# Mixture attention's beginning in another order, with scores in accumulator banks

## What was changed

- The four score tiles of the first pair are written to the four accumulator banks and no longer to the ring.
- TensorE does two filler matmuls after `project1(0)`, then the scores, the one-hot transposes, `value(0)`, `choose(1)`, `value(1)`; `choose(2)`, `choose(3)`, `choose(0)` follow one by one ahead of the next values.
- ScalarE loads the table of exponentials ahead of `project1(0)`, and evacuates both forms of the one-hots, bf16 and the rows for the store; before, VectorE evacuated the rows. Its exponentials and its splits of pieces 13 to 15 are spread between the masks.
- VectorE reads `value(0)` between the scores, and `weights1(0, i)` comes behind later values.
- The DMA queue stores the one-hot rows after the load of piece 15 (before: of piece 17), and loads masks 4 to 7, then piece 16, then masks 8 to 11, then piece 17. The low part of piece 16 is made at e = 5 rather than at e = 2.

```diff
+IN_ACC = {("score1", 0, i): i for i in range(4)}
+RING_TILES = [t for t in PSUM_TILES if t[0] not in IN_ACC]
+TILE_NO = {name: i for i, (name, _) in enumerate(RING_TILES)}
+FILL_NO = {name: i for i, (name, _) in enumerate(PSUM_TILES)}
...
+read_behind(("score1", 0, 3), ("val", 0, 1))
+read_behind(("score1", 0, 2), ("val", 0, 1))
...
-SPLITS1 = {-1: {2: (16,), 6: (17,)}, 0: {1: (18,), 3: (19,), 5: (20,), 7: (21,)},
+SPLITS1 = {-1: {5: (16,), 6: (17,)}, 0: {1: (18,), 3: (19,), 5: (20,), 7: (21,)},
...
         def bank(*name):
+            if name in IN_ACC:
+                return four[IN_ACC[name]]
             return ring[TILE_NO[name] % RING]
...
-                if n == 15 + RAW - 1:
-                    sp.wait_ge(dve_evac, evacuated("onehot_t", 1))
+                if n == 15:
+                    sp.wait_ge(act_evac, evacuated("onehot_t", 1))
                     sp.dma_start(onehot_hbm[:, :], onehot_rows).then_inc(rows_written, 16)
                     sp.wait_ge(rows_written, 16)
-                    for j in range(FROM_PE, MASKS):
+                    for j in range(FROM_PE, E0):
+                        load_mask(j)
+                elif n == 16:
+                    for j in range(E0, MASKS):
                         load_mask(j)
...
             project1(0)
+            keep_busy(2)
             for small in range(2):
                 score1(0, small)
-            value(0)
             pe.wait_ge(onehot_done, 1)
             for hf in range(2):
                 p = open_tile("onehot_t", hf)
...
                 last.then_inc(tiles_filled, 1)
+            value(0)
             pe.wait_ge(onehot_bf_done, 2)
-            for j in range(3):
-                choose(j)
+            choose(1)
             value(1)
...
                             pe.wait_ge(wo_added, 2)
+                            pe.wait_ge(dve_evac, evacuated("score1", 0, 3))
...
-                    if c < 0 and e == 0:
-                        choose(3)
+                    if c < 0 and e < 3:
+                        choose((2, 3, 0)[e])
...
+            nc.scalar.preload_act_table_set("exp_and_others")
             project1(0)
             split(12)
-            split(13)
-            for i in range(4):
-                exponential(0, i)
-            split(14)
             for hf in range(2):
                 act.wait_ge(tiles_filled, filled("onehot_t", hf))
-                A(onehot_t[0:64, hf * HT:(hf + 1) * HT], bank("onehot_t", hf)[0:64, 0:HT],
-                  ACT.Copy).then_inc(onehot_bf_done, 1)
-            for j in range(3):
-                choose(j)
-            split(15)
+                p = bank("onehot_t", hf)[0:64, 0:HT]
+                A(onehot_t[0:64, hf * HT:(hf + 1) * HT], p, ACT.Copy).then_inc(onehot_bf_done, 1)
+                A(onehot_rows[:, hf * HT:(hf + 1) * HT], p, ACT.Copy).then_inc(act_evac, 1)
+            exponential(0, 0)
+            choose(1)
+            exponential(0, 1)
+            split(13)
             for c in range(-1, C1):
                 for e in range(E0):
-                    if c < 0 and e == 0:
-                        choose(3)
+                    if c < 0 and e < 3:
+                        choose((2, 3, 0)[e])
+                    if c < 0 and 1 <= e < 3:
+                        exponential(0, e + 1)
+                        split(e + 13)
...
-                    if c < 0 and e < 4 or 0 <= c < C1 - 1 and 2 <= e < 6:
-                        weight1(c + 1, e if c < 0 else e - 2)
+                    if c < C1 - 1 and 2 <= e < 6:
+                        weight1(c + 1, e - 2)
...
-            for i in range(4):
-                score1(0, i)
+            score1(0, 0)
+            score1(0, 1)
             value(0)
-            for hf in range(2):
-                dve.wait_ge(tiles_filled, filled("onehot_t", hf))
-                dve.wait_ge(onehot_bf_done, hf + 1)
-                V.tensor_copy(onehot_rows[:, hf * HT:(hf + 1) * HT],
-                              bank("onehot_t", hf)[0:64, 0:HT]).then_inc(dve_evac, 1)
-            for i in range(4):
-                weights1(0, i)
+            score1(0, 2)
+            score1(0, 3)
             value(1)
...
-                    if 0 <= c < C1 - 1 and 1 <= e < 5:
+                    if c < C1 - 1 and 1 <= e < 5:
                         weights1(c + 1, e - 1)
```

More of the change, by code:

```diff
@@ L138, in psum_order @@
         add("dve", "score1", 0, i)
+    for hf in halves:
+        add("act", "onehot_t", hf)
     value(0)
-    for hf in halves:
-        add("dve", "onehot_t", hf)
-    for j in range(3):
-        choose(j)
+    choose(1)
     value(1)
@@ L214 @@
 PSUM_TILES = psum_order()
-TILE_NO = {name: i for i, (name, _) in enumerate(PSUM_TILES)}
+IN_ACC = {("score1", 0, i): i for i in range(4)}
+RING_TILES = [t for t in PSUM_TILES if t[0] not in IN_ACC]
+TILE_NO = {name: i for i, (name, _) in enumerate(RING_TILES)}
+FILL_NO = {name: i for i, (name, _) in enumerate(PSUM_TILES)}
 READ_NO = {}
@@ L521, in filled @@
         def filled(*name):
-            return TILE_NO[name] + 1
+            return FILL_NO[name] + 1
         def evacuated(*name):
@@ L631, in open_tile @@
             def open_tile(*name):
-                n = next_tile[0]
-                assert PSUM_TILES[n][0] == name, (PSUM_TILES[n], name)
+                assert PSUM_TILES[next_tile[0]][0] == name, (PSUM_TILES[next_tile[0]], name)
                 next_tile[0] += 1
+                if name in IN_ACC:
+                    return four[IN_ACC[name]]
+                n = TILE_NO[name]
                 if n >= RING:
-                    before_it, reader = PSUM_TILES[n - RING]
+                    before_it, reader = RING_TILES[n - RING]
                     if reader == "act":
```

## What the kernel has to compute

```python
def _L0_ffn_ref(x, w_q, w_k, w_gate, value_experts, output_experts):
    B, N, DIM = (2, 512, 256)          # here x is (16, 38, 256)
    HEADS, DIM_HEAD, EXPERTS = (8, 64, 8)
    q = (x @ w_q).reshape(b, n, HEADS, DIM_HEAD).transpose(0, 2, 1, 3)
    k = (x @ w_k).reshape(b, n, HEADS, DIM_HEAD).transpose(0, 2, 1, 3)
    gates = jax.nn.sigmoid((x @ w_gate).reshape(b, n, HEADS, EXPERTS).transpose(0, 2, 1, 3))
    sel = jnp.argmax(gates, axis=-1)
    gm = jax.nn.one_hot(sel, EXPERTS, dtype=x.dtype) * gates
    values = jnp.einsum('bhne,ehdk,bnd->bhnk', gm, value_experts, x)
    sim = jnp.einsum('bhid,bhjd->bhij', q * SCALE, k)
    causal_mask = jnp.triu(jnp.ones((n, n), dtype=bool), 1)
    sim = jnp.where(causal_mask, jnp.finfo(sim.dtype).min, sim)
    attn = jax.nn.softmax(sim, axis=-1)
    out = jnp.einsum('bhij,bhjk->bhik', attn, values)
    out = jnp.einsum('bhne,ehkd,bhnk->bhnd', gm, output_experts, out)
    return out.sum(axis=1)
```

## Baseline

| what | before |
|---|---|
| median of 3 runs (lowest, highest) | 429.5 us (426.85, 430.56) |
| the profiled execution: time, span | 426.89 us, 424.8 us |
| mean granted TensorE clock | 0.98 |
| busy share: TensorE, VectorE, ScalarE, GpSimd | 93%, 67%, 44%, 19% |
| matmuls | 3482 |
| TensorE's waits from 164 to 178 us: for the scores' reader, for the bf16 one-hots, for a masked copy | 0.9, 1.4, 1.4 us |
| ScalarE's table load ahead of the exponentials | 1.28 us, at 164.38 us |
| the masks' source, one-hot rows evacuated by VectorE | at 170.01 us, 0.85 us for both halves |
| splits of pieces 14 and 15 on GpSimd | at 169.68 and 173.63 us, 2.35 us each |

### Profiler output for the unedited kernel

One profiled execution on the slowest core, in us unless ns is written; L12 is line 12 of the kernel. 1 busy time (PEld: TensorE's weight loads), 2 busy tenths in 40 slices (PEclk: granted clock), 3 DMA queues, 4 the chain that ended last, 5 costly groups with the idle time before them and its releaser, 6 DMA issues.

```text
span 424.8 us, 8764 instructions
## 1 busy us (share of the span) xinstructions
PE 396.1 (93%) x3482; PEld 342.3 (81%) x3482; DVE 284.1 (67%) x584; ACT 189.0 (44%) x444; POOL 80.1 (19%) x54
## 2 busy tenths in 40 slices
PE   8999889999999897899999999999899969899996
PEld 5768788788887566698998999998895757689993
DVE  0496367857788977758995898799766697650112
ACT  1486776456678157623244254225203424313123
POOL 0244044605671603400000002000000121020000
PEclk9989999999999899699999999999999998999999
DMA  8916010100120012583351365265100000005812
GB/s 296 344 55 224 35 51 0 51 2 25 52 76 2 6 45 64 157 227 118 105 159 56 108 190 138 81 177 216 44 2 0 3 4 2 4 0 165 280 52 100
DMA packets 15400, 39.43 MB, mean 93 GB/s; under 512 B 2616, under 2 KB 3768, under 8 KB 15232
## 3 DMA queue, kind: packets, MB, share of 16 engines
q1 hardware_dynamic: 13776, 37.51, 28.2%
q10 hardware_dynamic: 1584, 1.36, 0.9%
HBM read 37.66 MB, written 1.20 MB: 91 GB/s over the span
## 4 chain that ended last, share of the span: by engine, by line
PE 75%; DVE 15%; ACT 5%; issue 3%; POOL 1%; DVEq 0%; ACTq 0%
PE ring L705 11%; PE ring L706 9%; PE ring L707 9%; PE acc L705 5%; PE acc L706 5%; PE acc L707 5%; PE ring L1195 4%; PE ring L1206 4%; PE ring L695 3%; PE ring L682 2%; PE ring L834 2%; PE ring L763 2%; ACT region_x L1378 2%; DVE region_x L1584 1%; PE ring L890 1%
## 5 line engine op out<-in xcount | busy, mean ns | idle before, releaser
L705 PE MATMUL ring<-hn_hi,w_hi 128*128 128x304 f32 x256 | 82.6, 323 | 4.5 <-POOL w_lo L2125 1.6
L706 PE MATMUL ring<-hn_lo,w_hi 128*128 128x304 f32 x256 | 78.2, 305 | 0.0
L707 PE MATMUL ring<-hn_hi,w_lo 128*128 128x304 f32 x256 | 77.8, 304 | 0.0
L705 PEld LDWEIGHTS ring<-hn_hi,w_hi 128*128 128x128 f32 x256 | 48.9, 191 | 9.3 <-POOL w_lo L2125 3.8
L705 PE MATMUL acc<-act_hl,w_hi 128*128 128x304 f32 x160 | 49.8, 311 | 2.9 <-POOL act_hl L2154 1.9
L706 PEld LDWEIGHTS ring<-hn_lo,w_hi 128*128 128x128 f32 x256 | 49.0, 191 | 0.1
L707 PEld LDWEIGHTS ring<-hn_hi,w_lo 128*128 128x128 f32 x256 | 49.0, 191 | 0.0
L706 PE MATMUL acc<-act_hl,w_hi 128*128 128x304 f32 x160 | 48.8, 305 | 0.0
L707 PE MATMUL acc<-act_hl,w_lo 128*128 128x304 f32 x160 | 48.6, 304 | 0.0
L2125 POOL TENSOR_TENSOR w_lo<-raw,w_hi 128x1024 fp32r<-128x1024 f32 (+1 forms) x16 | 36.5, 2291 | 51.4 <-ACT w_hi L1305 51.4
L1887 DVE TENSOR_TENSOR act_hl<-region_x 128x1216 fp32r<-128x1216 f32 x32 | 44.8, 1419 | 0.3
(11 more groups left out here) (260 smaller groups left out, 773.0 us busy)
## 6 DMA issues: line engine op xcount, KB each, us to landing
raw<-in_pieces SPq DMA_DIRECT2D x26, 512.0 KB, 4.0
region_x<-onehot_rows SPq DMA_DIRECT2D x56, 152.0 KB, 3.9
region_x<-in_mlp SPq DMA_DIRECT2D x9, 512.0 KB, 4.8
raw<-in_mlp SPq DMA_DIRECT2D x7, 512.0 KB, 3.9
region_x<-in_patches SPq DMA_DIRECT2D x6, 288.0 KB, 5.3
csb<-in_csb SPq DMA_DIRECT2D x1, 1514.0 KB, 13.3
raw<-in_pieces SPq DMA_DIRECT2D x4, 256.0 KB, 3.0
out<-region_x SPq DMA_DIRECT2D x4, 256.0 KB, 2.0
```

Source lines behind the costliest of these rows:

```text
L705: mm(out, w[0][cols_w], x[0][cols_x], start=start, stop=False)
L706: mm(out, w[0][cols_w], x[1][cols_x], start=False, stop=False)
L707: return mm(out, w[1][cols_w], x[0][cols_x], start=False, stop=stop)
```

## Timing with the edit

Faster: a run takes 1.1% less time than it did.

| what | before | after |
|---|---|---|
| median (lowest, highest) of 5 runs each | 428.2 us (426.85, 430.56) | 423.8 us (421.01, 425.09) |
| ratio, 95% interval | | 0.989 (0.986 to 0.992) |
| the profiled execution: time, span | 426.89 us, 424.8 us | 425.09 us, 423.0 us |
| mean granted TensorE clock | 0.98 | 0.98 |

The changed kernel was timed once more in the experiments: median 422.1 us, ratio 0.984 (0.981 to 0.988). The two intervals overlap from 0.986 to 0.988, a gain of 5 to 6 us.

What follows compares the result with a forecast made beforehand. Between 160 and 185 us TensorE was taken to bound the time only in part, held by waits and the 1.2 GHz clock. Gains 6.1 + 0.9 = 7.0 us, less 1.0, net 6.0: 429.5 - 6.0 = 423.5 us, range 420 to 427.5.

Steps and rivals of the forecast that it cites:

- The step on the gross gain: Start of expert mixture attention: 45 matmuls in 5.9 us instead of 12 gains 6.1, plus 0.9 us ring-bank wait, making 7.0.
- The step on the masks: One-hot store no longer waits for the split of piece 14; masks, about 5 us earlier, should just keep up.
- strongest way to the other side: Masks 4 and 5 late, splits block VectorE 2.35 us each, TensorE drops to 1.2 GHz: 434 us; slower given 0.04.
- The step on what comes back: Three GpSimd splits among VectorE's masked copies and weights1: one block or more outlasts the ring, returning 1.0 us.
- The predicted net figure: Saving where expert mixture attention begins: 7.0 us gained less 1.0 us coming back, net 6.0 us.
- the saving reaches the end: From 180 us on TensorE is busy throughout, so the 6.0 us should reach the end: 423.5 us.

## Afterwards

### Why the prediction was right, and where one step missed

**The main cause.** The change made the kernel faster, to 0.989 of the time before (428.2 us) in one measurement and 0.984 in another, because TensorE no longer stands still at the beginning of the mixture attention. From the first matmul of its projections to the first transpose of its softmax weights the stage took 32.4 us before and 25.8 us after, 25.9 us in a second trace. Of these 6.6 us, 3.7 are three waits of TensorE that are gone (0.9 for a bank of the ring that held a score tile, 1.4 for the bf16 one-hots, 1.4 for a masked copy of VectorE). Some 2.4 us more are the work that TensorE did behind those waits at 1.2 GHz: against the same stretches of the old order with filler matmuls in the waits, where the clock read 1.00, value(1) (the matmuls for expert 1) took 0.8 us more, `choose(3)` (those for mask 3) 0.3 and value(2) 1.3. The last 0.5 us are smaller differences, 0.2 of them within value(0). After the change the granted clock reads 1.00 throughout the stretch from 168 to 192 us. The part that the low clock has in the 6.6 us rests on one trace of the kernel before.

**What does it is banks and order together.** With the scores put back into the ring of four PSUM banks, and VectorE reading all four score tiles ahead of value(0) as that needs, the stage took 29.5 us: 3.7 of the 6.6 us were lost, 1.8 of them in waits of TensorE for the reader of the scores. With the banks alone in the old order it took 31.2 us, and the one-hots came no sooner (11.4 us after the start of the stage in both), so that the wait for them only grew from 1.4 to 2.7 us. The 1.3 us by which it was shorter are value(2) at full clock, and one trace doesn't show that the banks brought that. The two parts are therefore not worth a fixed amount each. The banks let TensorE reach the one-hots early, and the new order of ScalarE and VectorE is what makes early one-hots and early masked copies of that. No run takes out the two filler matmuls or the earlier load of the table of exponentials by themselves, so their shares are open.

**The low clock was a consequence more than a cause.** With filler matmuls in the three waits of the kernel before and nothing else changed, the clock stayed at 2.4 GHz and the stage was still 31.1 us long. VectorE's masked copy of value(1) began 17.1 us after the start of the stage in any case, behind two one-hot copies, four softmax sums and a block by GpSimd; after the change it began at 10.3 us (starts of the stage: 158.85 and 160.78 us). VectorE's timeline, before and then after:

```profile
175.93 0.86 DVE L1858 COPY_PREDICATED region_x<-region_x,ring 128x304 f32<-128x304 int32 x2
```

```profile
171.08 0.50 DVE L1872 COPY_PREDICATED region_x<-region_x,ring 128x304 f32<-128x304 int32 x1
```

Of the slow work only that behind 17.1 us, 1.3 us, came back.

**The step on the gross gain** held in kind and nearly in size. The prediction had counted 45 matmuls in 12 us where the later pace, 91 in 12 us, needs 5.9 us, and added the 0.9 us wait: 7.0 us. It was 6.6 us. The pace was set a little high: from 168 to 180 us the changed kernel started 83 matmuls, not 91, and by that pace the same sum gives 6.4 us.

**The step on the masks** held. The prediction said that masks about 5 us earlier should just keep up. The queue began to issue them 11.9 us after the start of the stage, 17.6 before, and no wait of VectorE or TensorE appears behind the mask of value(4). With the store of the one-hot rows and the loads of all masks back behind piece 17 of the weights, VectorE waited 8.1 us for that mask, and the kernel took 431.4 us, more than before the change. Late masks were also what the prediction named as its strongest way to the other side, and that did not come about.

**The step on what comes back missed.** The prediction gave 1.0 us back to VectorE's small products held by GpSimd's splits, more than the ring of four banks could absorb. The blocks came, two in the stage: 1.16 and 0.81 us for products that take 0.17 us when free, each ending within 0.1 us of a GpSimd instruction. But TensorE had no wait behind them; the ring absorbed both. The Trainium skill, in "GPSIMD Engine Reference", section 1 "Specifications", says that GpSimd shares its SBUF interfaces with VectorE and contends with VectorE's instructions that have two SBUF inputs; the trace agrees, since the products held for 1.16 and 0.81 us read two SBUF tensors.

**What came back in its place** was 0.5 us, through the DMA queue, a path that the prediction had not counted. The load of piece 17 of the weights stood behind eight loads for masks 8 to 11, which took 5.5 us to issue (the DMA queue of the changed kernel, 8 loads in one line):

```profile
178.28 5.50 SPq L590 DMA_DIRECT2D region_x<-onehot_rows  x8
```

ScalarE's split of it waited 1.3 us, and this pushed the copies ahead of the first experts: from the transposes to the first expert it was 7.9 us, against 7.4 before. With piece 17 ahead of those masks it was 7.4 us again. 7.0 less 1.0 had given 6.0; what the traces show is 6.6 less 0.5 or 0.6, and 6.0 us stand at the third normalisation in both traces. The predicted net figure was right through two errors that cancel, each of about 0.4 us.

**The time itself had some luck too.** The forecast of 423.5 us started from 429.5 us, the median of three runs. Five runs gave 428.2 us, and 6.0 us less than that is 422.2 us. The two medians measured for the changed kernel, 423.8 and 422.1 us, lie on both sides of it.

**From the stage to the end.** The prediction said that the saving reaches the end, and the times bear it out within what they can tell (a gain of 4.6 us by one ratio, 6.7 by the other, 6.0 up to the third normalisation). Single traces mislead here. In the first trace only 3.7 us were left at the fourth normalisation, because TensorE worked at 1.2 GHz for longer around 350 us: 16 matmuls there took 6.5 us, and the granted clock from 350 to 360 us was 0.77. In the second trace of the same kernel they took 4.9 us at 0.93, and the stretch from the third to the fourth normalisation was 1.8 us shorter. Why the lower level lasts longer there in one execution than in another stays open.

### What to carry to other kernels

Before counting a low clock as lost time, ask what the work behind it waits for: fill the waits, and what doesn't come back belongs to another engine's order of work. Banks freed for an engine are worth what the next engine makes of them, so change the order of the reader in the same step, and look at which transfers the faster stage now wants earlier and which others they push back in the same queue. Measure such a change by landmarks inside the stage; stretches of identical code differed by up to 3 us between single traces here.

### What was not expected of the hardware

- With the banks alone TensorE waited longer (2.7 us for the one-hots, not 1.4), the clock fell at nearly the same place, and yet it was over sooner: value(2) ran at 1.00 and 1.3 us came back, though the wait ahead of value(2) ended at the same 17.7 us after the start of the stage. Why is open.
- Issuing one mask load of 152 KB took the DMA queue 0.6 to 0.7 us, so eight of them held a following load of weights by 5.5 us.
- The granted clock from 350 to 360 us, in code that is the same, was 0.83 in the kernel before, 0.77 and 0.93 in two traces of the changed kernel, and 0.51 in the one with fillers. The stretch from the third to the fourth normalisation was 40.4 to 43.5 us long with it.
